# Attention with maxima taken ahead: another order and another distribution of the 48 products of a round

**Profile.** The page is one execution under the profiler, slowest core; times in us unless marked ns, Lnnn a source line. Parts: engine busy times, 40 slices in busy tenths (PEclk is TensorE's granted clock), DMA queues, the critical chain, the costliest instruction groups (busy, mean ns, idle before and its releaser), DMA issues. The chain is left out here.

```text
span 1216.2 us, 28725 instructions
## 1 busy us (share of the span) xinstructions
PE 1146.1 (94%) x11328; PEld 784.3 (64%) x11328; DVE 869.0 (71%) x2202; ACT 599.7 (49%) x1108; POOL 534.8 (44%) x738
## 2 busy tenths in 40 slices
PE   7999999999999999999999999999999997777896
PEld 6788888886555555555555555554588876675665
DVE  7765677764677777777777777775488886664766
ACT  4322222224556655566566556567344434436774
POOL 1000000012776667777666777767766530000443
PEclk9999999999999999999999999999999999998997
DMA  8979877885565444566444566621499965754565
GB/s 295 337 258 301 276 278 261 293 249 166 131 140 116 104 99 112 131 139 140 106 102 100 118 135 139 138 76 62 141 326 304 309 235 152 262 152 159 161 175 172
DMA packets 178341, 223.43 MB, mean 184 GB/s; under 512 B 9888, under 2 KB 105632, under 8 KB 177952
## 3 DMA queue, kind: packets, MB, share of 16 engines
q1 hardware_dynamic: 178208, 221.61, 62.2%
HBM read 143.69 MB, written 77.63 MB: 182 GB/s over the span
## 5 line engine op out<-in xcount | busy, mean ns | idle before, releaser
L1075 ACT ACTIVATE p_t<-p_bank 128x512 f32<-128x512 f32 (+1 forms) x608 | 304.7, 577 | 182.8 <-PE p_bank L1183 180.3
L939 DVE CUSTOM_DVE_ANT_0 tried<-p_bank,ban 128x128 bf16<-128x128 f32 (+3 forms) x512 | 237.2, 485 | 71.5 <-PE p_bank L1162 69.7
L1162 PE MATMUL p_bank<-k_stack,q_stack 96*128 96x512 f32 (+3 forms) x768 | 278.6, 377 | 4.3 <-DVE mx_ab L942 2.3
L1183 PE MATMUL p_bank<-q_stack,k_stack 97*128 97x512 f32 (+3 forms) x768 | 259.1, 357 | 9.8 <-ACT p_t L1075 8.5
L942 DVE TENSOR_REDUCE mx_ab<-p_bank 128x1 f32<-128x512 f32 x256 | 176.0, 687 | 57.0 <-PE p_bank L1162 55.5
L1162 PEld LDWEIGHTS p_bank<-k_stack,q_stack 96*128 96x128 f32 x768 | 144.3, 189 | 102.4 <-issue 39.9
L824 POOL TENSOR_SCALAR_AFFINE_SELECT p_t<-p_t 128x128 f32<-128x128 f32 (+2 forms) x288 | 103.7, 362 | 160.8 <-ACT p_t L1075 154.1
L1183 PEld LDWEIGHTS p_bank<-q_stack,k_stack 97*128 97x128 f32 x768 | 145.2, 190 | 44.4 <-ACT p_t L1075 29.5
L1202 PE MATMUL p_bank<-p_t,v_tile 128*32 128x512 f32 (+3 forms) x1536 | 164.7, 497 | 0.1
L835 POOL TENSOR_TENSOR p_sum<-p_sum,p_t 128x512 f32<-128x512 f32 x128 | 159.8, 1276 | 0.0
L1458 POOL TENSOR_TENSOR kept_o_sum<-kept_o_sum,kept_x_in 128x512 f32<-128x512 f32 x30 | 38.5, 1282 | 180.2 <-ACT kept_o_sum L1486 179.1
(11 more groups left out here) (133 smaller groups left out, 2102.3 us busy)
## 6 DMA issues: line engine op xcount, KB each, us to landing
q_stack<-q_hi SPq DMA_DIRECT2D x64, 256.0 KB, 6.5
k_stack<-k_hi SPq DMA_DIRECT2D x30, 512.0 KB, 9.8
x_in<-in_x SPq DMA_DIRECT2D x8, 1024.0 KB, 10.0
x_t<-in_x_t SPq DMA_DIRECT2D x8, 1024.0 KB, 9.0
k_hi<-k_hi_s SPq DMA_DIRECT2D x8, 1024.0 KB, 5.8
k_lo<-k_lo_s SPq DMA_DIRECT2D x8, 1024.0 KB, 7.8
v_rows<-v_out SPq DMA_DIRECT2D x8, 1024.0 KB, 7.6
q_hi<-q_hi_s SPq DMA_DIRECT2D x8, 1024.0 KB, 4.2
```

The source lines that it names most:

```text
L939: dve.tensor_tensor_reduce(scrap, got, ban0[:] if i == 0 else ban[:, CH - w:CH], 1.0, -3e38, ALU.add, ALU.max, to[:, col:col + 1]).then_in ...
L1075: act.activation(pt[:, k % SLOTS_P, u * m:(u + 1) * m, 0:w], bank[:, SB + n % SR, 0:m * w].rearrange("p (m w) -> p m w", m=m), ACT.Exp, sc ...
L1162: pe.matmul(bank[:, to, 0:w], qs[it % SLOTS][0:R, i * P // CH, h, i * P % CH:i * P % CH + P], ks[it % SLOTS][0:R, h, t0:t0 + w], start=Tru ...
L1183: mm = pe.matmul(bank[:, SB + n % SR, h % m * w:(h % m + 1) * w], ks[slot][0:R + 1, h, j * P:(j + 1) * P], qs[slot][0:R + 1, sh, h, CH - w ...
```

**Timings so far.**

| | before |
|---|---|
| median of 3 runs, us | 1216.27 (1214.09 to 1217.82) |
| profiled execution, us | 1217.93, span 1216.2 |
| busy share PE, PEld, DVE, ACT, POOL | 94%, 64%, 71%, 49%, 44% |
| 400 to 800 us: attention rounds alone | granted clock 1.00 |

**Task.**

```python
qh = (q @ Wq.T).reshape(Bq, Sq, N_HEADS, hd).transpose(0, 2, 1, 3)
kh = (k @ Wk.T).reshape(Bq, Sq, N_HEADS, hd).transpose(0, 2, 1, 3)
vh = (v @ Wv.T + bv).reshape(Bq, Sq, N_HEADS, hd).transpose(0, 2, 1, 3)
scores = jnp.einsum('bhsd,bhtd->bhst', qh, kh) * scale
mask = jnp.triu(jnp.ones((Sq, Sq), dtype=bool), k=0).at[0, 0].set(False)
scores = jnp.where(mask, -jnp.inf, scores)
probs = jax.nn.softmax(scores, axis=-1)
out = jnp.einsum('bhst,bhtd->bhsd', probs, vh)
```

**Patch.** The products for the maxima stand in tables: the order of the 16 and of the 32 (head, block of rows, and for the 32 which half of the columns), and for each group how many stand ahead of each of its eight scores. Before, the order went by heads and widths, the groups got 9, 8, 8, 7, 8, 8 products by a weight, and these stood evenly between the scores (2, 1, 1, ... in the first group, 1 ahead of each score otherwise, none ahead of the last score of the fourth). Widths are 128, 256, 384 and 512 columns eight times each for the products that cross the diagonal, and sixteen times 512 for the others, before and after. The first sixteen products of the first round stand between the projections, one in each place, in both kernels.

```diff
-    CHUNKS = [(h, i, 0, (i + 1) * P, True) for h in range(HG) for i in range(ST // 2)]
+    FIRST = [(0, 0), (3, 1), (2, 2), (3, 2), (2, 1), (0, 2), (1, 3), (3, 0), (2, 0), (0, 1), (1, 0), (2, 3), (1, 1),
+             (1, 2), (0, 3), (3, 3)]
+    LATE = [(2, 5, 0), (1, 4, 1), (2, 7, 0), (0, 7, 0), (3, 5, 1), (3, 6, 1), (0, 5, 0), (3, 6, 0), (2, 7, 1),
+            (0, 6, 1), (2, 4, 0), (1, 6, 1), (1, 5, 0), (0, 5, 1), (2, 6, 1), (3, 4, 0), (0, 4, 0), (1, 6, 0),
+            (2, 5, 1), (3, 4, 1), (1, 5, 1), (3, 7, 0), (3, 7, 1), (2, 6, 0), (0, 7, 1), (0, 4, 1), (2, 4, 1),
+            (0, 6, 0), (1, 7, 0), (3, 5, 0), (1, 7, 1), (1, 4, 0)]
+    CHUNKS = [(h, i, 0, (i + 1) * P, True) for h, i in FIRST]
     EARLY = len(CHUNKS)
-    for h in range(HG):
-        for i in range(ST // 2, ST):
-            CHUNKS.append((h, i, 0, CH, False))
-            CHUNKS.append((h, i, CH, (i + 1) * P - CH, True))
+    for h, i, diag in LATE:
+        CHUNKS.append((h, i, CH, (i + 1) * P - CH, True) if diag else (h, i, 0, CH, False))
...
-    def portions(chunks, slots):
-
-        out = []
-        for i in range(slots):
-            out.append(-(-(chunks - sum(out)) // (slots - i)))
-        return out
-
-    def weight(n):
-        return 0.23 + CHUNKS[n][3] / 960
-
-    def shares():
...
-    PER, EARLY_AT = shares()
+    SHARE = [[1, 2, 0, 1, 1, 2, 1, 0], [0, 2, 0, 2, 1, 2, 1, 1], [4, 0, 1, 1, 1, 1, 0, 2], [1, 0, 0, 1, 0, 2, 2, 1],
+             [1, 1, 0, 0, 1, 3, 0, 1], [2, 1, 0, 2, 1, 0, 0, 1]]
+
+    def portions(g, chunks):
+        return SHARE[g] if chunks else [0] * (2 * HG)
+
+    PER = [sum(share) for share in SHARE]
+    EARLY_AT = 1 + min(g for g in range(len(GROUPS)) if sum(PER[:g + 1]) >= EARLY)
...
-                    for i, count in enumerate(portions(TAKES[it][g], max(1, len(ahead)))):
+                    for i, count in enumerate(portions(g, TAKES[it][g])):
                         if g == 0 and i == TURN_SLOT:
                             turn(2 * it + 1)
                         for _ in range(count):
```

More of the change, by code:

```diff
@@ L421, in project_attend_route @@
     DIAG = [k for k, (sh, j) in enumerate(STEPS) if P * j >= CH * sh]
-    CHUNKS = [(h, i, 0, (i + 1) * P, True) for h in range(HG) for i in range(ST // 2)]
+    FIRST = [(0, 0), (3, 1), (2, 2), (3, 2), (2, 1), (0, 2), (1, 3), (3, 0), (2, 0), (0, 1), (1, 0), (2, 3), (1, 1),
+             (1, 2), (0, 3), (3, 3)]
+    LATE = [(2, 5, 0), (1, 4, 1), (2, 7, 0), (0, 7, 0), (3, 5, 1), (3, 6, 1), (0, 5, 0), (3, 6, 0), (2, 7, 1),
[3 rows of a table added]
+    CHUNKS = [(h, i, 0, (i + 1) * P, True) for h, i in FIRST]
     EARLY = len(CHUNKS)
-    for h in range(HG):
-        for i in range(ST // 2, ST):
-            CHUNKS.append((h, i, 0, CH, False))
-            CHUNKS.append((h, i, CH, (i + 1) * P - CH, True))
+    for h, i, diag in LATE:
+        CHUNKS.append((h, i, CH, (i + 1) * P - CH, True) if diag else (h, i, 0, CH, False))
+    assert len(set(FIRST)) == HG * ST // 2 and len(set(LATE)) == HG * ST
     NC = len(CHUNKS)
@@ L658, in project_attend_route @@
             for g in range(len(GROUPS)):
-                first = sum(portions(TAKES[it][g], 2 * HG)[:TURN_SLOT])
+                first = sum(portions(g, TAKES[it][g])[:TURN_SLOT])
                 if g == EARLY_AT and it + 1 < NIT:
```

**After the run.** Faster: a run takes 1.2% less time than it did.

The changed kernel takes 1201.82 us (median of 6 runs, 1199.41 to 1204.46), the kernel before 1216.69 us beside it: a ratio of 0.9883, with a 95% interval of 0.9861 to 0.9904, or 14.9 us less. That is 1.2%, clear of the noise.

The account below looks back on a forecast made before the run. The prediction took waits for PSUM banks, chiefly VectorE's reads, to bound the stretches of scores in attention rounds. Its terms were summed to about 0.9 us a round, 14 us over fifteen rounds: 1202 us, between 1187 and 1218.

Parts of the forecast that it names:

- The groups that were to gain: Fifth and sixth groups of a round: stretches of scores held by VectorE's reads, to get 1.0 and 0.8 us shorter.
- The group that was to pay: Third group: two products more, 1.4 us of reads, counted as 0.5 us because scores were taken to wait for ScalarE.
- A detail that fell: Third group: four products now ahead of its first score, where scores wait for ScalarE; part of counting 0.5 us.
- The smaller terms: First group gains 0.4 us, of which ScalarE's output copies may keep half; second and fourth lose 0.4 us together.
- The sum: All six groups together: about 0.9 us less a round, 14 us over fifteen rounds, giving 1202 us.
- The step that failed: Stretches of scores: each lasts at least VectorE's reads of all products but the last three; fifth group's five take 2.8 us.
- A row that was misread: Attention rounds, over 400 us: waits for PSUM banks that VectorE frees hold the weight loads 30.3 us.
- The way to the other side: Third group pays 1.4 us, lumps exhaust banks and delay exponentials; a round loses 0.5 us, 1224 us; slower 0.15.

**Why the prediction was right, and where its rule failed.**

The time was right: 1202 us forecast, 1201.82 us measured. The main cause of the gain is that TensorE waits less for banks in the stretches of scores: a round shrinks from 35.73 to 34.79 us with the same products, the same columns and the same reads, and in 400 us of attention rounds the weight loads' waits for a bank fall from 45.3 to 32.3 us (gaps that cost nothing left aside). The waits for VectorE's reads are as long as before in sum; they have left the fifth and sixth group for the second and third, where they take the place of waits for ScalarE. The columns added to one group are taken from another, and over a round they cancel. What does not cancel is the waits.

- **The groups that were to gain.** The prediction took the fifth and sixth stretch to be held by VectorE, which frees the three banks of the products, and counted 1.0 and 0.8 us less there with one product less and narrower ones early. They lost 0.72 and 0.60 us. That VectorE held them is shown: with its full reads cut from 0.69 to 0.29 us in the kernel before, TensorE's work unchanged, they fell by 0.53 and 0.40 us and the first three stretches did not move. In columns, the change takes 640 and 512 from them, 0.29 and 0.24 us at 0.235 us for 512, the spacing of such matmuls where nothing waits; the rest, 0.43 and 0.36 us, is of the size that the short reads gave back. The terms were too large by a third or more, since the floor that TensorE's own work sets was not in them: without the long reads the two stretches still lasted 3.17 and 3.15 us, which less those columns is 2.88 and 2.91 us, and the change brought them to 2.98 and 2.95, while the prediction's terms ask for 2.70 and 2.75.
- **The group that was to pay.** For two products more in the third group, 1.4 us of reads, the prediction counted 0.5 us, because the scores there wait for ScalarE anyway. It was 0.52 us, and the reason holds: with ScalarE's copies of the outputs cut short in the kernel before, this stretch fell from 4.17 to 3.67 us; with the same cut in the changed kernel it stayed at 4.69 us. The change fills with products a half microsecond that ScalarE's copies had left open, and ScalarE no longer sets the length. Its weight loads now wait 0.67 us for VectorE; that VectorE is the limit there is read from these waits and was not tried.
- **A detail that fell.** The prediction counted on the four products that now stand ahead of the third group's first score. With every group's products spread evenly between its scores, the third stretch lasts the same 4.69 us. The number of products filled the gap, not the lump.
- **The smaller terms.** The first group was to gain about 0.2 us and gained 0.34; the second and fourth were to lose 0.4 together and lost 0.22.
- **The sum.** The terms as given, 1.0, 0.8 and 0.2 less 0.4 and 0.5, add up to 1.1 us; the prediction wrote 0.9, and the round gave 0.94. The two oversized terms are made up for by the smaller ones and by that slip, without which the forecast would have been about 1200 us. That it came within 0.2 us is luck: the time is better than the steps behind it.
- **The step that failed** is the rule that a stretch lasts VectorE's reads of all its products but the last three. It was tested on its own. With the new numbers of products alone it asked for a round 0.3 to 0.5 us shorter, and the round was 0.03 us longer (1215.03 us against 1215.32, ratio 1.0001). With the new order alone it asked for a change under 0.2 us either way, and the round was 0.56 us longer (1223.18 us, ratio 1.0063). Order and numbers together, spread evenly, made it 0.48 us shorter (1206.78 us, ratio 0.9935), and the places between the scores the other 0.46 us (the whole change, ratio 0.9883). What the runs put in its place: a product waits for the read of the third one before it (there are three banks), so the order decides where a wait falls, and a stretch lasts until its last wait and then as long as the work that TensorE still has behind it. In the fifth group of the kernel with the new order alone, two full products came first; the last wait ended after 1.89 us, but 1.95 us of scores and products stood behind it. Before, it ended after 3.04 us with 0.67 us behind, and in the changed kernel after 2.32 us with the same 0.67 us behind: that is the whole of the fifth group's 0.72 us. So it counts where a slow read stands, not only how many there are: the sum over the reads is a bound, and the prediction used it as the length.
- **A row that was misread.** Of the 30.3 us that the prediction put down to waits for VectorE, 9.2 us are eleven gaps of 0.84 us in front of the sixth group's first weight load. The same gap stands ahead of other groups with no releaser but "issue", while TensorE still works on the values. It costs nothing.
- **The way to the other side** (the third group pays 1.4 us and the lumps run out of banks) did not come. A bank is missing after the third group's second product for 0.32 us, and the stretch is no longer for it than with the products spread evenly.

TensorE's busy share says little here. From 400 to 800 us the profile has it busy for 392.07 us before and 399.88 us after; but with the new numbers alone it was busy for 396.62 us and the round no shorter, and with order and numbers spread evenly for 399.14 us while 0.46 us a round was still to be had. The Trainium skill, "Perfetto Trace Analysis", section "Identifying the Most-Contended Engine", says that a matmul's busy share is not a good measure of how close a kernel is to roofline, its limit. The trace agrees, by those numbers; the reason that the section gives, that pipelined instructions look smaller in a trace, is not shown by any run here.

Open in part is why the places in the fourth, fifth and sixth group bring 0.25, 0.13 and 0.22 us. With the products spread evenly, the last score of the fourth and of the fifth group waits 0.18 us for ScalarE and the last product of the sixth 0.29 us for VectorE, in each of 14 rounds; in the changed kernel none of these waits is left. But the places were taken away together, and which of them matters was not tried.

**What to carry to other kernels.**

Where three engines hand banks round, follow each stretch to its last wait and add what stands behind it; a slow read early in a stretch can cost more than the same read at its end, where the next phase hides it. Work that is to move is best moved into a stretch whose length another engine sets already, and the gain comes only when the stretch that it leaves gets shorter too, for which order and number have to be changed together: each alone brought nothing or a loss here.

**What was not expected of the hardware.**

A score of 128 columns costs TensorE more than its columns. In the fifth stretch of the kernel with the new order alone, the weight loads of a full product and of such a score took 0.35 us from 642.92 to 643.27 us, where nothing waited; a full product and a score of 512 columns took about 0.47 us in the kernel before with VectorE's full reads cut short. So 384 columns less save about 0.12 us, where the 0.235 us for 512 would give 0.18. Three such scores one behind the other in the fifth group of the changed kernel took 0.11 us each (weight loads from 633.80 to 634.13 us), where that figure would give 0.06. This is a part of why the fifth stretch did not get below 3.17 us with the short reads, where 2.7 us comes out of the columns alone.
